# Two of eight PSUM places copied by VectorE in the build of an adjacency matrix

## What was changed

ScalarE copies places 0 to 5 of each window, and VectorE places 6 and 7, after it has made the one-hot arrays of the next window. VectorE counts its copies in a semaphore of its own, and TensorE and SyncE wait for both semaphores, with an increment between the two waits. VectorE reads the eight places of a turn into registers of its own, as ScalarE does.

```diff
+            lead = sem("lead")
+            SPLIT = 6
...
             @block.vector
             def _(dve):
+                reg = [dve.alloc_register(f"place_too{w}") for w in range(WT)]
+
+                def evacuate(k, w):
+
+                    dve.wait_ge(multiplied, k * WT + (w + 1))
+                    at = bass.ds(dve.snap(reg[w], min_val=0, max_val=2 * TURN - WINDOW), WINDOW - SPLIT)
+                    dve.tensor_copy(built[:, SPLIT:2 * TURN, :][:, at, :], slots_of[:, w % 2, SPLIT:WINDOW, 0:NB * G]).then_inc(
+                        evacuated_too, 1)
+
...
+                        if w:
+                            evacuate(k, w - 1)
+                        elif isinstance(k, int):
+                            dve.load(reg, places_i[0:1, 0:WT])
+                        else:
+                            evacuate(k - 1, WT - 1)
+                            dve.load(reg, places_i[0:1, bass.ds(k * WT, WT)])
+                            wait(dve, stored, (k - 1) * 16)
                 turns(dve, TURNS_B, body)
+                evacuate(TURNS_B - 1, WT - 1)
...
                         wait(pe, evacuated, n)
+                        pe.sem_inc(lead, 1)
+                        wait(pe, evacuated_too, n)
...
-                        at = bass.ds(act.snap(reg[w], min_val=0, max_val=2 * TURN - WINDOW), WINDOW)
-                        act.copy(built[:, at, :], slots_of[:, w % 2, :, 0:NB * G]).then_inc(evacuated, 1)
+                        at = bass.ds(act.snap(reg[w], min_val=0, max_val=2 * TURN - WINDOW), SPLIT)
+                        act.copy(built[:, at, :], slots_of[:, w % 2, 0:SPLIT, 0:NB * G]).then_inc(evacuated, 1)
...
                     sp.wait_ge(evacuated, (k + 1) * WT)
+                    sp.sem_inc(paced, 1)
+                    sp.wait_ge(evacuated_too, (k + 1) * WT)
                     sp.sem_inc(paced, 1)
```

More of the change, by code:

```diff
@@ L924, in gnn_moe_kernel @@
         with stage_of() as block:
-            hot, used, multiplied, evacuated, stored, paced = (
-                sem(n) for n in ("hot", "used", "multiplied", "evacuated", "stored", "paced"))
+            hot, used, multiplied, evacuated, evacuated_too, stored, paced = (
+                sem(n) for n in ("hot", "used", "multiplied", "evacuated", "evacuated_too", "stored", "paced"))
+            lead = sem("lead")
+            SPLIT = 6
             slots_of = psum.rearrange("p (q b) (s c) -> p q (b s) c", q=2, s=2)
```

## The program it belongs to

```python
def gcn_layer(x, W, b, src, dst, num_nodes):
    ones = jnp.ones(src.shape[0], dtype=x.dtype)
    deg = jax.ops.segment_sum(ones, dst, num_segments=num_nodes)
    dinv = jnp.where(deg > 0, jax.lax.rsqrt(deg), 0.0)
    norm = dinv[src] * dinv[dst]
    h = x @ W
    msg = h[src] * norm[:, None]
    out = jax.ops.segment_sum(msg, dst, num_segments=num_nodes)
    return out + b

src = jnp.concatenate([edge_index[0], loop])
dst = jnp.concatenate([edge_index[1], loop])
h = gcn_layer(x, W1, b1, src, dst, num_nodes)
h = gcn_layer(h, W2, b2, src, dst, num_nodes)
h = gcn_layer(h, W3, b3, src, dst, num_nodes)
```

## Where the time went without the edit

| what | before |
|---|---|
| time, median of 3 runs | 6682.49 us (6681.05 to 6686.13) |
| the profiled execution: its own time, its span | 6685.31 us, 6683.5 us |
| the span's busy shares | TensorE 73%, VectorE 42%, ScalarE 34%, GpSimd 33% |
| the stage, 412 to 1376 us: busy | TensorE 737.49 us, VectorE 618.19 us, ScalarE 574.72 us |
| granted TensorE clock and DMA traffic in the stage | 0.54, 161 GB/s |
| issue of a turn's store seen in the timeline | at 706.61 us |

### Its profile

How to read it: one execution, slowest core, us unless ns; L and a number is a source line. 1 busy time by engine, 2 the same in 40 slices (tenths; PEclk the granted TensorE clock), 3 DMA queues, 4 the chain that set the end, 5 groups by cost and what they waited for, 6 DMA issues and landing times. The chain is left out here.

```text
span 6683.5 us, 111988 instructions
## 1 busy us (share of the span) xinstructions
PE 4908.8 (73%) x39613; PEld 3953.4 (59%) x39614; DVE 2824.2 (42%) x7375; ACT 2251.3 (34%) x3242; POOL 2234.5 (33%) x2179
## 2 busy tenths in 40 slices
PE   7447777747799999779999978999935999950000
PEld 5324444436688888668888867888833666530000
DVE  8866666665677777444343421000051111111116
ACT  1136565623434433443433344333311232210000
POOL 0010000000345454235545420000007777777761
PEclk9975555556899999989999999999957999975555
DMA  0023433321223223222322323333342222241113
GB/s 14 16 86 154 173 156 171 159 97 65 72 76 82 75 77 79 66 74 75 80 76 78 79 71 87 103 98 101 87 143 57 57 51 56 51 127 17 17 44 123
DMA packets 302112, 563.40 MB, mean 84 GB/s; under 512 B 79937, under 2 KB 213160, under 8 KB 294713
## 3 DMA queue, kind: packets, MB, share of 16 engines
q1 hardware_dynamic: 229914, 531.29, 24.7%
q0 software_dynamic: 69536, 14.71, 3.1%
q10 hardware_dynamic: 2304, 12.58, 0.5%
HBM read 315.30 MB, written 243.46 MB: 84 GB/s over the span
## 5 line engine op out<-in xcount | busy, mean ns | idle before, releaser
L1267 PE MATMUL psum<-arena 128*128 128x256 bf16 x21609 | 2491.2, 274 | 117.5 <-ACT arena L1283 74.3
L1267 PEld LDWEIGHTS psum<-arena 128*128 128x128 bf16 x21609 | 2070.8, 98 | 360.3 <-ACT arena L1283 78.6
L689 POOL DMA_INDIRECT sorted<-arena x1024 | 1028.6, 1005 | 2526.8 <-POOLq L687 1530.2
L1794 POOL DMA_INDIRECT arena<-table,arena x1024 | 1080.1, 1055 | 312.1 <-issue 312.1
L1283 ACT COPY arena<-arena 128x1568 bf16<-128x1568 bf16 x588 | 867.0, 1499 | 520.7 <-PE psum L1267 346.4
L986 ACT CAST arena<-psum 128x1568 f32 x392 | 574.7, 1466 | 428.1 <-PE psum L972 428.1
L965 PE MATMUL psum<-arena 128*128 128x196 bf16 x3136 | 618.6, 355 | 0.7 <-DVE arena L939 0.7
L965 PEld LDWEIGHTS psum<-arena 128*128 128x128 bf16 x3136 | 356.8, 123 | 113.6 <-DVE arena L939 0.8
L1858 DVE COPY arena<-arena 128x4 f32<-128x4 f32 x16 | 2.9, 184 | 995.1 <-DMA arena<-table,arena 995.1
L1782 POOL DMA_INDIRECT spread<-node_feat,arena x49 | 49.3, 1006 | 1107.9 <-POOLq L149 1093.3
L653 DVE TENSOR_TENSOR arena<-psum,arena 128x392 f32<-128x392 f32 x128 | 72.5, 567 | 817.6 <-PE psum L612 817.6
(11 more groups left out here) (324 smaller groups left out, 5248.9 us busy)
## 6 DMA issues: line engine op xcount, KB each, us to landing
arena<-adjacency SPq DMA_DIRECT2D x588, 392.0 KB
adjacency<-arena SPq DMA_DIRECT2D x49, 3136.0 KB
y_dram<-arena SPq DMA_DIRECT2D x196, 128.0 KB, 1.7
arena<-y_dram SPq DMA_DIRECT2D x28, 896.0 KB, 11.7
table<-arena SPq DMA_DIRECT2D x21, 896.0 KB
sorted<-arena POOLq DMA_INDIRECT x1024
arena<-table,arena POOLq DMA_INDIRECT x1024
arena<-in_x_dram SPq DMA_DIRECT2D x2, 6144.0 KB
```

What stands on the lines that cost most here:

```text
L689: pool.indirect_dma_start(out=rows[:, :], out_offset=bass.IndirectOffsetOnAxis(ap=row_u[:, r:r + 1], axis=0), in_=stage[:, r, :], in_offse ...
L1267: last = pe.matmul(to, cells_bf[:, s_ * NB + c, :], part[:, c, :], start=c == 0 and i == 0, stop=c == NB - 1 and i == 2)
L1794: pool.indirect_dma_start(out=slot_of(i)[:, r, 0:EW], out_offset=None, in_=table2[:, :], in_offset=bass.IndirectOffsetOnAxis(ap=idx2_all[: ...
```

## Timing with the edit

Change in run time: +0.98%.

The changed kernel takes 6749.44 us (median of 4 runs, 6746.13 to 6753.18), the kernel before 6683.88 us on the same chip: 65.6 us more, a ratio of 1.0098 with a 95% interval of 1.0081 to 1.0116. The forecast of 6728 us, with a range to 6795, had the direction, and the time lies in the range; the added 66 us are more than the 47 that it counted.

What follows compares the result with a forecast made beforehand. It took ScalarE's copy as not the sole limit, with TensorE's own gap remaining. A 4 us gain against costs of 14, 20 and 17 us made 47 us slower than 6683: forecast 6728 us, between 6675 and 6795.

Steps and rivals of the forecast that it cites:

- ScalarE's shorter copy: In the quick windows, ScalarE's copy up to 0.35 us shorter wins only about 0.02 us each, 4 us.
- The gap of 0.23 us: Ahead of TensorE's last product, issue time put down to reading eight registers, which stays however early ScalarE's copy ends.
- the strongest way to the other side: TensorE's floor is lower outside a turn's first window; quick windows win 0.15 us each, 30 us: 6653 us; faster 0.2.
- Other windows, with an issue gap of 1.37 us: Windows with period 3.2 us, where TensorE's issue gap before the last product means no faster copy helps.
- VectorE's round of 2.15 us: VectorE's added copy, 0.5 us, plus its builds, against quick periods of 2.0 to 2.1: 0.07 us on 196 windows, 14 us.
- TensorE's increment and second wait: Ahead of each window's last product, one more wait and an increment on TensorE cost 0.05 us: 20 us.
- VectorE's reading of eight registers: Once per turn on VectorE, counted at 0.35 us on 49 turns from TensorE's like reading: 17 us.

## Review

### Why the prediction was right in direction and short in size

The main cause of the 66 us is that the one-hot arrays of a window come late. VectorE can copy its two places of a window only behind that window's last product (the one that adds what the window before left), and it makes the one-hots in program order behind the copy. That closes a round, from the last product over the copy and the two builds to the products and the last product two windows on, of 4.52 us or 2.26 per window where it was followed. The quick windows of the kernel before, the last four of a turn's eight, in which no store runs, take 2.06 to 2.09. In them TensorE's queue began a window 0.14 us after the last product of the one before, with the one-hots ready for 1.47 us; in the changed kernel it begins 0.35 us after, 0.05 us behind the finished one-hots. On 196 quick windows these 0.21 us are 41 us, and all that such a window lost. The experiment on it: with both copies counted in one semaphore, a VectorE copy of all its 196 columns, of 98 and of 8 gave 0.38, 0.27 and 0.21 us for that start.

The rest lies in the other four windows of a turn, as the trace has it: the increment and the second wait ahead of the last product add 0.14 us to each (28 us), the one-hots are late there too, above all in the second window, which VectorE builds behind its own register reading (19 us), and TensorE's register readings, slow while a store runs, take 0.51 us less in a turn (25 us back). 41 + 28 + 19 - 25 is 63, as the stage grew from 955.9 to 1018.5 us between its first and last copy. These are shares of the time as it passed; what one of them would give back if it were taken out by itself is another figure, as the increment and the wait are also a part of the round.

- **ScalarE's shorter copy would win 0.02 us in a quick window, 4 us in all, since TensorE had a gap of its own.** This step failed. With ScalarE copying six places and nothing added the kernel took 27 us less, and quick windows fell to 1.89 to 1.96 us. The gap of 0.23 us that was taken for a floor stood in the first window of a turn. In the quick windows TensorE's register reading ended 0.17 us ahead of the copy, and that was there to be won. It was the strongest way to the other side as it was put, 30 us; it came, and the added work ate it.
- **Other windows, with an issue gap of 1.37 us, aren't helped by a faster copy, and the gap is TensorE's reading of registers.** Right. With six places copied the two longest windows of a turn still took 3.16 and 3.14 us, and with the reading left out no window was long and the kernel took 153 us less.
- **VectorE's round of 2.15 us would cost 0.07 us on 196 windows, 14 us.** Mis-sized: it cost 0.21 us on these windows, 41 us. The sum of VectorE's work was near: copy to build 0.48 us, the builds 0.60 and 0.97 and a little between, some 2.1. But it was taken for VectorE's alone and set against the old period. The round goes through TensorE and covers two windows. With VectorE's copy 0.34 us shorter, from its start to that of the next build, a quick window took 0.17 us less, half of it, which tells this round from a limit by VectorE's busy time.
- **TensorE's increment and second wait would cost 0.05 us a window, 20 us.** The term that was mis-sized most. Put on the kernel before by themselves they cost 58 us, 0.15 us a window. In the changed kernel they take the same 0.15 us, from 0.17 to 0.32 us between the register reading and the last product, 59 us on 392 windows. In the quick windows they stand where the wait for ScalarE's copy was, so that they use up what the shorter copy won.
- **VectorE's reading of eight registers would cost 0.35 us a turn, 17 us.** Not run by itself. The trace has 0.60 us for the reading, 0.44 us of issue ahead of the build behind it in each of 48 turns, and TensorE's start of the second window of a turn 0.41 us later than before. What it cost in the end is not shown: the first three windows of a turn, where it lies, took 9.15 us against 8.85 before, but 9.16 with TensorE's two instructions alone, in a kernel in which VectorE reads nothing.

So the direction was right because the cost was sought on VectorE and TensorE, and that the size came near was luck, with errors standing against each other. The gain in the quick windows was counted too small (4 us, where the trace has 29), VectorE's round too small (14 for 41), TensorE's instructions too small (20 for 59), VectorE's reading about as the trace has it (17 for 19), and 25 us that TensorE's readings under the store gave back were not thought of. From 47 that leads to 65. (The 47 on top of 6683 us make 6730, for which the forecast had 6728.)

That a third buffer for the one-hots would loosen the round was not tried, and neither was another order of copy and builds on VectorE, nor VectorE's copy with nothing at all added to TensorE's queue.

### What to carry to other kernels

Before work goes to an engine with idle time, look at what ends that idle time and where the new work stands in program order. VectorE had 339 us of idle time ahead of its builds, but a copy that waits for a late result of the window holds back builds that needed only an earlier one, and the engine loses its lead; follow the new round through all engines and divide its length by the windows that it covers. Count an engine's queue as well as its busy time: in the stage here TensorE's addresses, register reading and waits fill a quick window, 1.94 us where nothing is waited for, and the increment and the wait that were added between them cost their full 0.15 us, though the wait was met at once. An experiment that puts another instruction in the place of the one that it takes out shows only the difference of the two, here 18 us for 59.

### What the runs showed that was not expected

An increment and an already met wait ahead of one matmul cost 0.15 us on TensorE: 0.30 instead of 0.14 us from the end of the copy to the product where they were put on the kernel before, 0.32 instead of 0.17 us from the register reading to the product in the changed kernel. Even one value computed there for a doubled count cost 0.10 us.

TensorE's reading of eight registers from SBUF takes 0.59 us, and up to 1.84 us in the kernel before while a store of 3.1 MB runs.

The largest cost of the stage is in neither copy: leaving out TensorE's reading of eight registers per window took 153 us off (6532.83 against 6686.26 us). Of the 3.2 us that a turn got shorter, 2.7 are in the three windows in which the store of a turn runs.
